# Four recurrent layers on one core: attention maxima taken in 64-row halves, scores issued three chunks ahead of the sums, and the last experts with a standing W1

## The edit

Heads, in both layers: the stack without its ninth product (64 rows) also lies in rows 64 to 127 of second tiles `qd` and `kd`, so one `fill` issues two matmuls, one for each half of the array's rows, into two banks, and one reduction takes the maximum of up to 1024 columns. `pM` is now two slots of two banks and `pS` three slots of one bank; each score chunk and each exponential is at most 512 columns wide, and TensorE issues the chunks three ahead of the sums that need them. The transposed maxima go through `pS` and are kept by ScalarE. The stacks of a head take 12 transfers in place of 6.

Last experts: a copy of the tile's W1 (with its bias as four more columns) is TensorE's stationary operand, so the hidden layer comes out transposed and needs no transposition; bias and rectification are split between ScalarE and VectorE; the tiles are unrolled. Each tile's result is scattered to its tokens by GpSimd as soon as it is there, from a list of tokens that GpSimd scatters beside the tokens and reads back behind the third head; at the end four plain loads take the place of 16 gathers. The denominators are inverted packed over 128 partitions, ahead of the tiles, and spread through a round trip to DRAM; the scaling of the sums lies between tiles 6 to 9.

The diff, cut to its core (most removed lines stand in the listing above):

```diff
 def causal_plan(causal):
...
+        units.append([(b, max(b * BLK, lo), (b + 1) * BLK) for b in range(NB) if (b + 1) * BLK > lo])
...
+        blocks = [(b, min(BLK, hi - b * BLK)) for b in range(NB) if b * BLK < hi]
+        for k in range(0, len(blocks), 2):
+            runs.append((i, blocks[k:k + 2], causal and k + 2 >= len(blocks)))
...
 def attention_heads(nc, K, layer, causal, scatter=None):
...
+    ITEMS = len(runs)
+    chunks = [(u, cols) for u, blocks in enumerate(units) for cols in blocks]
...
+    SLACK = 2
+    LEAD = SLACK + ITEMS // 3
...
+    FILLED, RING = 2, 3
+    HALF = 64
...
+    TURN_UNIT = min(u for u in range(NT) if upto[u] + LEAD >= ITEMS + SLACK)
+    TURN_AT = first_chunk[TURN_UNIT + 1] + RING
+    EVENTS = NC + 1
...
+        qd = [S.sb(f"qd{i}", [P, T], BF16) for i in range(ROUND)]
+        kd = [S.sb(f"kd{i}", [P, T], BF16) for i in range(ROUND)]
         vh = [S.sb(f"vh{i}", [P, NT, VW]) for i in range(ROUND)]
...
+        pS = S.ps("pS", [P, RING, BLK])
...
         pO = S.ps("pO", [P, BLK])
         preset, scored, exped, filled, taken, splitting, split, rows_in, v_in, used, ot_kept, zeroed = (
...
+                for r in range(PARTS):
+                    n = PARTS if r < PARTS - 1 else PARTS - 1
+                    rows = slice(HALF + r * PARTS * HD, HALF + (r * PARTS + n) * HD)
+                    sp.dma_start(qd[c % ROUND][rows, :], K.parts[0][h, 0:n].rearrange("a d t -> (a d) t"))\
+                      .then_inc(stacked[c % ROUND], 16)
+                    sp.dma_start(kd[c % ROUND][rows, :], K.parts[1][h, r].unsqueeze(0).broadcast_to([n, HD, T]))\
...
+            def fill(p, c, j):
...
+                for k, (b, w) in enumerate(blocks):
+                    rows = slice(k * HALF, (k + 1) * HALF)
+                    last = k == len(blocks) - 1
+                    mm = pe.matmul(pM[:, slot, k * BLK:k * BLK + w], (qs, qd)[k][c % ROUND][rows, i * P:(i + 1) * P],
+                                   (ks, kd)[k][c % ROUND][rows, b * BLK:b * BLK + w], start=True,
+                                   stop=not (masked and last))
+                if not masked:
...
+            def turn(p, c, event):
+                e, slot = event
+                if not isinstance(e, int) or e >= RING:
+                    pe.wait_ge(exped, e - RING + 1)
+                pe.wait_ge(split, ROUND * p + c + 1)
+                pe.transpose(pS[:, slot, :].bitcast(BF16)[:, 0:P], max_parts[:, :, :].rearrange("p a t -> p (a t)"),
+                             K.ident_b[:, :]).then_inc(scored, 1)
...
             def score_chunk(p, c, n):
...
+                e = EVENTS * h + place(p, c, n) + 1
+                slot = (EVENTS * c + place(p, c, n) + 1) % RING
                 if n == 0:
...
+                    pe.wait_ge(exped, e - RING + 1)
+                diag = causal and c0 == u * P
+                mm = pe.matmul(pS[:, slot, 0:c1 - c0], ks[c % ROUND][0:STK + PARTS, u * P:(u + 1) * P],
+                               qs[c % ROUND][0:STK + PARTS, c0:c1], start=True, stop=not diag)
+                if diag:
+                    mm = pe.matmul(pS[:, slot, 0:P], K.ident_b[:, :], K.neg_below[:, :], start=False, stop=True)
...
             def one_head(p, c):
                 for u in range(NT):
...
+                    sum_unit(p, c, u)
+                    new = [(c + n // NC, n % NC) for n in range(first_chunk[u + 1] + RING, first_chunk[u + 2] + RING)]
+                    new = [(d, n) for d, n in new if exists(p, d)]
+                    todo = [(c + d, j) for d, j in ahead(u) if exists(p, c + d)]
+                    behind = [-(-(i + 1) * len(new) // (len(todo) + 1)) for i in range(len(todo))]
+                    for k in range(len(new) + 1):
+                        fill_all(p, [f for f, at in zip(todo, behind) if at == k])
+                        if k < len(new):
+                            d, n = new[k]
+                            if d == c and n == TURN_AT and exists(p, c + 1):
...
+                width = sum(w for _, w in blocks)
...
+            to_slots = bass.IndirectOffsetOnAxis(ap=K.slot3_i[:, t:t + 1], axis=0)
+            pool.indirect_dma_start(out=K.x3_slots, out_offset=to_slots, in_=K.xn[:, t, :], in_offset=None)\
+                .then_inc(self.scattered, 16)
+            pool.indirect_dma_start(out=K.token_of, out_offset=to_slots, in_=K.token_ids[:, t:t + 1], in_offset=None)\
+                .then_inc(self.scattered, 16)
     def finish(self, pool):
+        K = self.K
+        pool.wait_ge(self.scattered, 32 * NT)
+        pool.dma_start(K.slot_token[:, :], K.token_of.rearrange("(j p) o -> p (j o)", p=P),
+                       allow_slow_non_contiguous=True).then_inc(self.listed, 16)
+        pool.wait_ge(self.listed, 16)
...
 def experts_top1(nc, K, out):
...
-            def load(i, n):
-                if reused(i):
-                    sp.wait_ge(turned, 2 * i + n - 1)
-                sp.dma_start(rows[n][:, :], slots[2 * i + n]).then_inc(rows_in[n], 16)
-            sp.dma_start(sums[:, :], K.head_out[:, 0:HD, :]).then_inc(heads_in, 16)
-            sp.dma_start(den[:, :], K.head_out[:, HD:HD + 1, :].broadcast_to([HEADS, HD, T])).then_inc(heads_in, 16)
-            every_tile(sp, load)
+            def load(k):
+                if k >= RING:
+                    sp.wait_ge(turned, k - RING + 1)
+                sp.dma_start(rows[:, k % RING, :], slots[k]).then_inc(rows_in[k % RING], 16)
+            for k in range(L3_TILES):
+                load(k)
+            for n in range(RING):
+                sp.wait_ge(spread[n], 16 * len(range(n, L3_TILES, RING)))
+            for c in range(NB):
+                ts = slice(c * TPB, (c + 1) * TPB)
+                sp.dma_start(got[:, ts, :], y_rows[:, ts, :]).then_inc(got_in[c], 16)
...
+            pool.dma_start(packed[:, :], K.head_out[:, HD, :].rearrange("h (c t) -> h c t", c=HD)).then_inc(den_in, 16)
+            pool.dma_start(sums[:, :], K.head_out[:, 0:HD, :]).then_inc(sums_in, 16)
+            pool.wait_ge(inverted, 1)
+            pool.dma_start(K.head_inv.rearrange("h (c t) -> (h c) t", c=HD), packed[:, :]).then_inc(inv_stored, 16)
+            pool.wait_ge(inv_stored, 16)
+            pool.dma_start(den[:, :], K.head_inv.unsqueeze(1).broadcast_to([HEADS, HD, T])).then_inc(inv_in, 16)
+            for k in range(L3_TILES):
+                pool.wait_ge(kept, k + 1)
                 pool.indirect_dma_start(
+                    out=K.y_tokens, out_offset=bass.IndirectOffsetOnAxis(ap=K.slot_token[:, k:k + 1], axis=0),
+                    in_=outs[:, k % RING, :], in_offset=None).then_inc(spread[k % RING], 16)
+            for n in range(RING):
+                pool.wait_ge(spread[n], 16 * len(range(n, L3_TILES, RING)))
...
+            def open_tile(k):
+                n = k % 2
+                pe.wait_ge(turn_kept, k + 1)
+                pe.wait_ge(w1_kept, k + 1)
                 for f in range(L3_F):
+                    bank, done, free = (pA, opened_a, rectified_a) if f < 2 else (pB, opened_b, rectified_b)
+                    if k >= 2 and f % 2 == 0:
+                        pe.wait_ge(free, k - 1)
+                    mm = pe.matmul(bank[:, n, f % 2 * P:(f % 2 + 1) * P], w1[:, n, f * P:(f + 1) * P], rowsT[:, n, :],
+                                   start=True, stop=True)
+                    if f % 2 == 1:
+                        mm.then_inc(done, 1)
+            def close_tile(k):
+                e, n = expert(pe, k), k % 2
+                if k >= 2:
+                    pe.wait_ge(kept, k - 1)
+                pe.wait_ge(rectified_a, k + 1)
                 for f in range(L3_F):
+                    if f == 2:
+                        pe.wait_ge(rectified_b, k + 1)
+                    mm = pe.matmul(pY[:, n, 0:D], innerT[:, n, f * P:(f + 1) * P], K.w2_3[:, bass.ds(e, 1), f, :],
                                    start=(f == 0), stop=(f == L3_F - 1))
                 mm.then_inc(closed, 1)
...
+            def rectify(k):
+                n = k % 2
+                act.wait_ge(opened_a, k + 1)
+                if k >= 2:
+                    act.wait_ge(closed, k - 1)
+                for f in range(2):
+                    last = act.activation(innerT[:, n, f * P:(f + 1) * P], pA[:, n, f * P:(f + 1) * P], ACT.Relu,
+                                          bias=w1[:, n, L3_H + f:L3_H + f + 1])
+                last.then_inc(rectified_a, 1)
...
             for c in range(NB):
-                act.wait_ge(weighed, (c + 1) * TPB)
-                act.activation(gate[:, c * TPB:(c + 1) * TPB, :], K.g[:, c * TPB:(c + 1) * TPB, :], ACT.Silu)\
-                   .then_inc(gated, 1)
+                act.wait_ge(got_in[c], 16)
+                for t in range(c * TPB, (c + 1) * TPB):
+                    last = act.activation(gate[:, t, :], got[:, t, :], ACT.Silu, scale=K.gate[:, t:t + 1])
+                last.then_inc(gated, 1)
...
+            def keep_w1(k):
+                e = expert(dve, k)
```

(172 more changed lines are left out.)

209 lines of the change are left out of this document (65 added, 144 removed).

## The computation

```python
def _L0_attn_ref(x, Wq, bq, Wk, bk, Wv, bv, Wo, bo):
    ...
    scores = jnp.einsum('bhtd,bhsd->bhts', q, k) * scale
    attn = jax.nn.softmax(scores, axis=-1)
    out = jnp.einsum('bhts,bhsd->bhtd', attn, v)
    ...
def _L3_ffn_ref(x, Wr, br, W1, b1, W2, b2):
    ...
    gate = jnp.max(probs, axis=-1)
    idx = jnp.argmax(probs, axis=-1)
    h1 = jnp.maximum(jnp.einsum('th,ehf->etf', xt, W1) + b1[:, None, :], 0.0)
    ye = jnp.einsum('etf,efh->eth', h1, W2) + b2[:, None, :]
    onehot = jax.nn.one_hot(idx, n_exp, dtype=xt.dtype)
    y = jnp.einsum('te,eth->th', onehot, ye) * gate[:, None]
```

## The kernel as it stood

| what | value |
|---|---|
| time, median of 3 runs | 2378.42 us (2370.42 to 2380.06) |
| the profiled execution: its time, its span | 2362.09 us, 2360.5 us |
| busy over the span: TensorE, VectorE, ScalarE | 1977.5, 1550.9, 1051.9 us |
| 300 to 700 us (heads of layer 0): TensorE, VectorE, ScalarE busy | 392.89, 349.02, 262.71 us; granted clock 0.99 |
| 1860 to 2200 us (heads of layer 3): the same | 339.41, 239.04, 185.76 us; granted clock 1.00 |
| 2240 to 2361 us (last experts): the same | 73.85, 47.17, 26.31 us; granted clock 0.80 |

### Profiler output for the unedited kernel

How to read it: one execution, slowest core, us unless ns; L and a number is a source line. 1 busy time by engine, 2 the same in 40 slices (tenths; PEclk the granted TensorE clock), 3 DMA queues, 4 the chain that set the end, 5 groups by cost and what they waited for, 6 DMA issues and landing times. The chain is left out here.

```text
span 2360.5 us, 34115 instructions
## 1 busy us (share of the span) xinstructions
PE 1977.5 (84%) x9995; PEld 777.2 (33%) x9996; DVE 1550.9 (66%) x3108; ACT 1051.9 (45%) x1389; POOL 312.1 (13%) x459
## 2 busy tenths in 40 slices
PE   3999999999999965799967664834799999999774
PEld 2123232232322223344444234822233333333143
DVE  4988888888888535745463373158777777777025
ACT  3166666666666742322222142322155555555422
POOL 0000000000000000000015463350300000000013
PEclk8599999999999986999988887957599999999887
DMA  3000000000000017000033853915200000000021
GB/s 125 13 13 13 14 24 14 13 13 24 13 13 13 4 37 293 1 0 0 0 118 117 263 179 124 270 43 184 67 16 23 23 21 13 23 23 14 15 60 51
DMA packets 55994, 134.82 MB, mean 57 GB/s; under 512 B 14560, under 2 KB 25056, under 8 KB 51664
## 3 DMA queue, kind: packets, MB, share of 16 engines
q1 hardware_dynamic: 36688, 88.47, 11.9%
q0 software_dynamic: 19168, 44.66, 6.2%
HBM read 84.84 MB, written 47.84 MB: 56 GB/s over the span
## 5 line engine op out<-in xcount | busy, mean ns | idle before, releaser
L713 DVE TENSOR_REDUCE heads_run_max<-heads_pM 128x1 f32<-128x512 f32 (+3 forms) x1664 | 996.9, 653 | 227.5 <-PE heads_pM L621 168.7
L698 ACT ACTIVATE heads_probs<-heads_pS 128x1024 f32<-128x1024 f32 (+4 forms) x896 | 785.4, 915 | 577.0 <-PE heads_pS L638 465.1
L621 PE MATMUL heads_pM<-heads_ks,heads_qs 72*128 72x512 bf16 (+3 forms) x1664 | 600.1, 391 | 35.2 <-DMA heads_ks<-k_parts_dram 25.3
L655 PE MATMUL heads_pO<-heads_probs,heads_vh 128*32 128x512 f32 (+3 forms) x3328 | 526.3, 585 | 0.4 <-ACT heads_probs L698 0.4
L638 PE MATMUL heads_pS<-heads_qs,heads_ks 75*128 75x512 bf16 (+3 forms) x1664 | 494.1, 370 | 2.0 <-ACT heads_probs L698 0.7
L621 PEld LDWEIGHTS heads_pM<-heads_ks,heads_qs 72*128 72x128 bf16 x1664 | 145.6, 98 | 553.7 <-DVE heads_run_max L713 420.1
L584 POOL DMA_DIRECT2D k_head_out_dram<-heads_ot x128 | 66.3, 521 | 1264.0 <-DVE heads_ot L740 1213.4
L638 PEld LDWEIGHTS heads_pS<-heads_qs,heads_ks 75*128 75x128 bf16 x1664 | 155.8, 99 | 181.1 <-ACT heads_probs L698 47.4
L655 PEld LDWEIGHTS heads_pO<-heads_probs,heads_vh 128*32 128x32 f32 x3328 | 78.2, 108 | 186.6 <-issue 166.1
L1310 DVE TENSOR_TENSOR top_hidden<-top_act_gate,top_pU 128x512 f32<-128x512 f32 x68 | 46.7, 687 | 93.2 <-ACT top_act_gate L1283 93.2
L1283 ACT ACTIVATE top_act_gate<-top_pG 128x512 f32<-128x512 f32 x68 | 40.6, 597 | 143.2 <-PE top_pC L1256 135.2
(11 more groups left out here) (339 smaller groups left out, 1867.5 us busy)
## 6 DMA issues: line engine op xcount, KB each, us to landing
heads_qs<-k_parts_dram SPq DMA_DIRECT2D x96, 96.0 KB
heads_ks<-k_parts_dram SPq DMA_DIRECT2D x96, 96.0 KB
k_h_slots_dram<-experts2a_outs POOLq DMA_DIRECT2D x24, 384.0 KB, 5.8
experts2b_rows<-k_hid_slots_dram SPq DMA_DIRECT2D x24, 384.0 KB
k_hid_slots_dram<-k_zeros SPq DMA_DIRECT2D x8, 1032.0 KB, 24.5
k_parts_dram<-proj_part SPq DMA_DIRECT2D x12, 512.0 KB, 3.9
first_w<-in_L_W_dram SPq DMA_DIRECT2D x6, 1024.0 KB, 10.3
experts2b_w<-in_L_W_dram SPq DMA_DIRECT2D x24, 256.0 KB, 8.0
```

The lines of the kernel that those rows point to most:

```text
L621: mm = pe.matmul(pM[:, slot, 0:w], qs[c % ROUND][0:STK, i * P:(i + 1) * P], ks[c % ROUND][0:STK, b * BLK:b * BLK + w], start=True, stop=no ...
L655: mm = pe.matmul(pO[b * 32:b * 32 + VW, c0 - b * BLK:c1 - b * BLK], vh[c][:, u, :], probs[u % 2][:, c0:c1], start=(u == 0), stop=(u == (4 ...
L698: act.activation(probs[u % 2][:, c0:c1], pS[:, (NC * c + n) % 2, o:o + c1 - c0], ACT.Exp)\
L713: dve.reduce_max(run_max[:, i, b:b + 1], pM[:, slot, 0:w], AX.X).then_inc(taken, 1)
```

## Measured

The kernel now needs 3.8% more time.

The changed kernel is slower: 2465.72 us (median of 10 runs, 2446.67 to 2486.43) against 2371.96 us for the kernel before (2366.68 to 2380.06), a ratio of 1.0378 with a 95% interval of 1.0347 to 1.0409.

What follows compares the result with a forecast made beforehand. Layer 0's heads were taken as bound by TensorE and VectorE together, layer 3's by TensorE; gains of 74 us, 48 us and about 48 us (experts) sum to 170 us, about 2210 us. Predicted 2212 us, 2150 to 2275.

Steps and rivals of the forecast that it cites:

- 1.5 us of handoffs a head: Layer 0's heads: an allowance on top of VectorE's 41 us a head, because three engines lie close together.
- 42.5 forecast: Layer 0: the expected us a head, 4.6 us less than 47.1, giving 74 us in 16 heads.
- if the two halves run side by side, TensorE drops below VectorE: Layer 0: with fills up to 22 us a head overlapping in halves, VectorE sets 41 us a head.
- VectorE, which was to become the bound: Layer 0: 32 reductions of an estimated 1.22 us, 39 us, plus some 2 us of small work a head.
- forecast at 3 us a head less: Layer 3's heads, bound by TensorE: pairs cut fill columns by 38%, from 17408 to 10752 a head; 48 us in all.
- 48 us were forecast: Last experts, taking 121 us before: gain from sooner rows, shorter tiles and no reciprocals at the end, about 48 us.
- 2.2 forecast: Experts' 23 tiles: about 2.2 us each in place of about 3.2, 23 us less.
- 16 were counted: Experts' end: no reciprocals there, where four of 3.27 us with their scalings stood, 16 us less.
- forecast 8 us sooner: Experts' start: the first rows, which took 11.3 us to land, expected 8 us sooner.
- The bad case: Halves don't overlap or TensorE's queue stalls: layer 0 at 47 us a head, near 2390 us; same 0.03, slower 0.04.

## Looking back

### Why the prediction was wrong

A gain of about 170 us was forecast and a loss of 90 us measured.

**The main cause of the loss: a stall at each head boundary, and the clock that it costs.** The forecast allowed 1.5 us of handoffs a head in layer 0, looked for them between the engines inside a head, and did not follow each queue across the boundary. TensorE's queue holds one unit's fills and scores, 1.8 us, between the last sums of a head and the first of the next, before and after. In that time VectorE has to copy the old sums out of the bank. Before, one reduction of 0.69 us stood ahead of the copy, and it was over 0.13 us in time. The change puts `sum_unit` first in its unit, so that two reductions, each now 1.22 us, stand ahead of the copy: TensorE stands still for 2.1 us (4.5 to 5.2 us where the loop turns back), and then, at 13 of 14 such boundaries, runs at a granted clock of 0.5 for 3 to 21 us, 11 us in the mean. Over heads 2 to 16 of layer 0 it stood still for 35.7 us (7.6 before), and some 140 us at half clock in place of 10 are an estimated 65 us more. The mean head there took 50.8 us (45.7 before, 42.5 forecast). Moving nothing but that copy ahead of the two reductions brought the clock between 300 and 700 us from 0.89 to 0.98, the head inside the loop to 45.2 us, and the whole kernel from 2462 to 2388 us: 74 of the 90 us. The Trainium skill, "TensorE: Matmul & The Clock Gate", Part 1, says that the array's clock is throttled by default and that activity releases the throttle. The trace agrees in kind: 1.00 before the pause, 0.50 behind it, 0.96 again later; what sets the length of the fall no run here shows.

With the stall gone the forecast would still have missed by some 175 us. Neither set of heads became shorter: layer 0's heads 2 to 16 took 695.1 us (685.8 before) and layer 3's 528.1 (483.6 before). The next two paragraphs give the reason as far as it is known. Besides, the three places where layer 0's loop turns back cost some 14 us more than before, in longer pauses (4.4 to 4.6 us against 2.4 to 2.6) and longer falls of the clock behind them.

**The halves save columns and give the time back.** The step "if the two halves run side by side, TensorE drops below VectorE" failed in its second half. They run side by side, but every passage between a 64-row pair and a full-height matmul costs 0.10 us (0.32 us from start to start in place of 0.215), a term that the forecast put at nothing. In layer 0, 16 units of 2.82 us replace 16 of 2.83; VectorE, which was to become the bound, waited 101.4 of 400 us for TensorE, and still 66.8 with the copy moved and the clock at 0.98. The Trainium skill's "TensorEngine Tiling (Array Packing)", Tiling Modes, Key Properties, says that changing the tiling mode drains TensorE, without a price. The trace is in line with it, at 0.10 us a change in this kernel; that a drain is what takes this time no run shows by itself.

**Layer 3, forecast at 3 us a head less, came out 3.3 us longer (36.5 against 33.2 inside the loop).** Its clock hardly fell (0.99 between 1900 and 2200 us), and the moved copy gave only 0.4 us a head. TensorE's order in one head, counted in the trace, has about 80 changes of shape (row halves, full height, column groups) where it had 32, so some 48 more, an estimated 4.8 us, against 2.8 us of columns saved (6656 at 2.4 GHz). With all 72 rows again, and so more columns, the head took 34.9 us. TensorE's once-a-head wait for one of the two wide slots is 0.7 us of what remains above 33.2; the rest, about 1 us, stays open.

**The experts' sum was right, its terms were not.** 48 us were forecast and 53 us came. The tiles of 1.87 us (2.2 forecast, 3.3 before) gave 32 us where 23 were counted, and the end behind them, without reciprocals and with a load of 2.73 us in place of the gathers, gave 19 where 16 were counted. But the first rows, forecast 8 us sooner, landed only 2 us sooner, 22.4 us behind the last head's copy (24.4 before). That the sum came so near is partly luck. With the heads of before and all else of the change the kernel took 2338 us in one run. Against it stand 15 to 21 us between the two sets of heads that nobody forecast and that no run isolated.

**The bad case was seen and mispriced.** The forecast named a stalling TensorE queue with a falling clock as the way to no gain, near 2390 us, with 3 in 100 for no change and 4 in 100 for a loss. It left layer 0's head at 47 us and let the falling clock cost no more than the 48 us that the experts gain. The head took 50.8 us, and the clock fell where TensorE has the most work. That the queue's order had changed at all stood in the diff.

### What to carry to other kernels

When an in-order queue is rearranged, write down the last instructions of one iteration and the first of the next on every engine, and look for a buffer whose release stands behind work of the next iteration. A pause of two microseconds on a dense TensorE can cost more than itself (here 2.1 us, and then 11 us at half clock in the mean): price it with the slow stretch behind it. Count the changes of array shape that a packed matmul brings; here a pair of halves that saves 0.215 us and sits alone between full-height matmuls pays 0.2 us for it.

### What the runs showed that was not expected

A change between 64-row and full-height matmuls costs 0.10 us each way at full clock, and the next weights are not loaded ahead across it: in the changed kernel the weight load of a half starts together with its matmul (501.13 and 501.14), where before the load of the next full-height weights ran 0.21 us ahead of its matmul at 501.50. The weight loads (PEld), changed and then before:

```profile
501.13 0.09 PEld L620 LDWEIGHTS heads_pM<-heads_ks,heads_qs 64*128 64x128 bf16 x1 [0.42 <-issue]
501.14 0.09 PEld L620 LDWEIGHTS heads_pM<-heads_kd,heads_qd 64*128 64x128 bf16 x1
...
501.29 0.10 PEld L621 LDWEIGHTS heads_pM<-heads_ks,heads_qs 72*128 72x128 bf16 x1
```

After pauses of one length, 2.13 us, the clock stayed at 0.5 for anything from nothing to 17 us, under a TensorE that is fully busy in the rows of the boundary above; behind the loop's turn the heads of before had falls of 0, 3.4 and 6.8 us in one kernel and 6.8, 3.4 and 27 us in the kernel with the new experts. What decides the length was not tested, so a single boundary, or a single turn, is no measure of it.
